# A four-layer tower on one core: final rows written by the experts, logits from parts, bf16 one-hot slot tables, and a shorter threshold search

### What is the reference?

```python
h = tok_ref(x, emb, alpha, beta)
h = h + rwkv_ref(layernorm(h), W, U, ..., Wk, Wv, Wr, Wo)
h = h + L0_ffn_ref(layernorm(h), Wr, br, W1, b1, W2, b2)
h = h + L1_attn_ref(layernorm(h), w_q, w_k, w_v, w_o)
h = h + L1_ffn_ref(layernorm(h), Wg, W1, W2)

def L0_ffn_ref(x, ...):              # E = 8, K = 2, HID = 512
    logits = x @ Wr + br             # top 2, softmax over the two
    out = sum of gate * (relu(x @ W1[e] + b1[e]) @ W2[e] + b2[e])

def L1_ffn_ref(x, Wg, W1, W2):
    probs = softmax(xt @ Wg)
    _, top_idx = top_k(probs.T, T // E)          # per expert
    sel = ...at[expert, top_idx].set(True)
    tok2exp = where(assigned, argmax(masked), argmax(probs))
    out = gate[:, None] * (gelu(xt @ W1[e]) @ W2[e])
```

### What was edited?

1. The L1 experts write final rows. The gathered row is 513 long (normalised x, h, gate); VectorE computes gate x result + h, and the scatter goes to the output itself. `combine_top1` goes.
2. `route` goes. `attention_out` takes the statistics of each half sequence as its rows are made, and ScalarE normalises. The L1 logits are the sum of a part made in `combine_project` and a part made in `attention_out`, by 8 further columns of the weights (w_v | Wg, and w_o | w_o Wg with the row means taken out), times the reciprocal deviation. The experts' weights are loaded in `dispatch_capacity`, which also stores the gates, one 4-byte element per row.
3. In `front` the logits are likewise an old part and a gated part, joined by four small VectorE operations; the transposes of the normalised rows go, and the block no longer waits for their stores.
4. `slot_table` is unrolled, with bf16 marks: three VectorE operations for 128 tokens, and one product with 2J columns (place in the tile, number of the tile).
5. The threshold search sums bf16 counts, and makes the next trial by one operation with two ors.
6. There are 71 and 39 tiles in place of 72 and 40.

```diff
 # front, on PE
-                if b > 0:
-                    ...
-                    route(b - 1)
+                old_logits(b)
...
+            gated_part(B - 1)
             output(B - 1)
-            route(B - 1)
 # front, on DVE
+            def join_logits(b):
+                dve.wait_ge(t_read, max(AT["L", b, 0], AT["M", b, 0]) + 1)
+                ...
+                s.step(dve.tensor_tensor(of(logits), of(logits), per_token(h_dev), ALU.mult))
+                s.step(dve.tensor_tensor(of(logits), of(logits), of(gated_logits), ALU.add))
+                s.step(dve.tensor_tensor(of(logits), of(logits), per_token(r_rstd), ALU.mult))
+                s.mark(dve.tensor_tensor(of(logits), of(logits), b_sb[:, :].unsqueeze(1).to_broadcast([P, TB, E]), ALU.add))
 # slot_table
-                    dve.tensor_tensor(by_high, count(J), of_token(high, J), ALU.is_equal).then_inc(high_marked, 1)
-                    dve.tensor_tensor(at_low[...], count(P), of_token(low, P), ALU.is_equal).then_inc(marked, 1)
-                    ...
-                    dve.tensor_tensor(by_high, by_high, of_token(number, J), ALU.mult).then_inc(marked, 1)
+            for n in range(W):
+                ...
+                dve.tensor_scalar(at_low[:, k * P:(k + 1) * P], count[:, :], low[:, n:n + 1], None, ALU.is_equal)
+                dve.tensor_scalar(at_high[:, k * 2 * J:k * 2 * J + J], count[:, 0:J], high[:, n:n + 1], number[:, 0:1], ALU.is_equal, ALU.mult)
+                last = dve.tensor_scalar(at_high[:, k * 2 * J + J:(k + 1) * 2 * J], count[:, 0:J], high[:, n:n + 1], tile_no[:, n:n + 1],
+                                         ALU.is_equal, ALU.mult)
 # experts, take_y
+                if last:
+                    x = slot(xin, c, XR, ROW)
+                    dve.scalar_tensor_tensor(out=slot(yout, c, X4, D), in0=y, scalar=x[:, 2 * D:2 * D + 1], in1=x[:, D:2 * D],
+                                             op0=ALU.mult, op1=ALU.add).then_inc(y_ready, 1)
 # attention_out, on DVE
+            for q in range(HQ):
+                ...
+                add(q)
+                statistics(q)
+                if q > 0:
+                    scale(q - 1)
+            scale(HQ - 1)
 # dispatch_capacity
+        @block.sync
+        def _(sp):
+            load_experts(sp, st, w1, w2, experts_in)
+            sp.wait_ge(gates_ready, 1)
+            sp.dma_start(rows_dram[:, 2 * D:2 * D + 1].rearrange("(n p) o -> p n o", p=P),
+                         gates[:, 0:NT].unsqueeze(2), allow_slow_non_contiguous=True).then_inc(gates_stored, 16)
...
-                pe.matmul(ps_cnt[:, 0:3], st["same"][:, :], cnt, start=True, stop=True).then_inc(summed, 1)
+                pe.matmul(ps_cnt[:, 0:3], same, cnt, start=True, stop=True).then_inc(summed, 1)
...
-                s.step(dve.tensor_tensor(level, level, raised_i, ALU.bitwise_or))
+                s.mark(dve.tensor_tensor(level, at, raised_i, ALU.bitwise_or))
                 if r < ROUNDS - 1:
-                    s.step(dve.tensor_tensor(trial, level.to_broadcast([P, 3]), st["steps"][:, 3 * r + 3:3 * r + 6],
-                                             ALU.bitwise_or))
+                    s.mark(dve.scalar_tensor_tensor(out=trial, in0=st["steps"][:, 3 * r + 3:3 * r + 6], scalar=raised_i,
+                                                    in1=at.to_broadcast([P, 3]), op0=ALU.bitwise_or, op1=ALU.bitwise_or))
+                s.wait()
 # tower
-    TILES0, TILES1 = 2 * NT + E, NT + E
+    TILES0, TILES1, ROW = 2 * NT + E - 1, NT + E - 1, 2 * D + 1
...
-            route(nc, st, "g1", a["L1_ffn_Wg"], None, xn1, a["L1_ffn_W1"], a["L1_ffn_W2"], experts1_in)
-            dispatch_capacity(nc, st)
+            dispatch_capacity(nc, st, TILES1, rows1, gates_stored, a["L1_ffn_W1"], a["L1_ffn_W2"], experts1_in)
...
-        combine_top1(nc, st, y1, out)
```

More of the change, by code:

```diff
@@ L32 @@
 LN_EPS = 1e-5
+WD = D + E
 ds = bass.ds
@@ L93, in load_experts, with front @@
                      w2[e].rearrange("(c p) n -> p c n", p=P)).then_inc(arrived, 16)
-def front(nc, st, tok_ids, emb, pos, alpha, beta, constants, decay, bonus, mix_k, mix_v, mix_r, wk, wv, wr, wo, w_router, r_bias, xn_dram):
-    h, ident, logits = st["h"], st["ident"], st["logits"]
+def front(nc, st, tok_ids, emb, pos, alpha, beta, constants, decay, bonus, mix_k, mix_v, mix_r, wk, wv, wr, wo, w_router, r_bias, rows_dram, rows_stored):
+    h, ident, logits, xr = st["h"], st["ident"], st["logits"], st["xn_out"]
     with ExitStack() as ctx:
@@ L122, in front @@
         router = small("router", C * E)
+        even_router = small("even_router", C * E)
+        neg_mean = small("neg_mean", E)
+        wo_turned = small("wo_turned", C * D)
+        out_router = small("out_router", C * E)
+        h_dev = small("h_dev", NT)
+        gated_logits = small("gated_logits", NT * E)
         b_sb = small("b", E)
         xn = small("xn", TB * D)
-        xr = small("xr", TB * D)
         xt = small("xt", 2 * C * (S + 1))
-        xrt = small("xrt", C * S)
         dif = small("dif", S)
@@ L280, in output, with small_logits, old_logits, gated_part @@
                     last.then_inc(out_ready, 1)
[L282 to L285, removed]
+            def small_logits(kind, b, left, right):
+                t = AT[kind, b, 0]
                 take_bank(t)
-                pe.wait_ge(t_read, t)
                 for n in range(TB):
                     for c in range(C):
-                        last = pe.matmul(bank(t)[:, n * E:(n + 1) * E], xrt[:, c * S + n * P:c * S + (n + 1) * P],
-                                         router[:, c * E:(c + 1) * E], start=(c == 0), stop=(c == C - 1))
+                        last = pe.matmul(bank(t)[:, n * E:(n + 1) * E], left(c, n), right(c), start=(c == 0), stop=(c == C - 1))
                 last.then_inc(t_made, 1)
+            def old_logits(b):
+                small_logits("L", b, lambda c, n: xt_of(b, c, 1, n * P, P), lambda c: router[:, c * E:(c + 1) * E])
+            def gated_part(b):
+                pe.wait_ge(gated_ready, (b + 1) * C)
+                small_logits("M", b, lambda c, n: gated[:, c * S + n * P:c * S + (n + 1) * P], lambda c: out_router[:, c * E:(c + 1) * E])
+            def turn_output_weights():
+                pe.wait_ge(later_in, 16 * (len(constants) + 2))
+                for c in range(C):
+                    last = pe.matmul(ps_o[:, CHUNK:CHUNK + E], st["ones"][:, :], router[:, c * E:(c + 1) * E], start=(c == 0), stop=(c == C - 1))
+                last.then_inc(mean_made, 1)
+                for c in range(C):
+                    for d in range(C):
+                        last = pe.transpose(ps_o[:, (c * C + d) * P:(c * C + d + 1) * P], weight(3, c, d * P, P), ident[:, :])
+                last.then_inc(wo_turning, 1)
+            def route_output_weights():
+                pe.wait_ge(even_ready, 1)
+                pe.wait_ge(wo_turned_ready, 1)
+                for c in range(C):
+                    for d in range(C):
+                        last = pe.matmul(ps_o[:, 2 * CHUNK + c * E:2 * CHUNK + (c + 1) * E], wo_turned[:, (c * C + d) * P:(c * C + d + 1) * P],
+                                         even_router[:, d * E:(d + 1) * E], start=(d == 0), stop=(d == C - 1))
+                last.then_inc(routing, 1)
             pe.wait_ge(ident_made, 2)
@@ L367, in take_turned, with take_logits @@
                     act.activation(xt_of(b, c, 1, half * CHUNK, CHUNK), bank(t), ACT.Copy).then_inc(t_read, 1)
[L369 to L375, removed]
+            def take_logits(kind, b, to):
+                t = AT[kind, b, 0]
                 act.wait_ge(t_made, t + 1)
-                act.activation(logits[:, b * TB * E:(b + 1) * TB * E], bank(t)[:, 0:TB * E], ACT.Copy).then_inc(t_read, 1)
+                act.activation(to[:, b * TB * E:(b + 1) * TB * E], bank(t)[:, 0:TB * E], ACT.Copy).then_inc(t_read, 1)
             def take_projected(b, d, i):
@@ L453, in _ @@
                         normalise_router(q)
-                    take_routed(b - 1)
+                take_logits("L", b, logits)
                 if b < B - 2:
@@ L645, in _ @@
             scale_r(HQ - 1)
+            join_logits(B - 1)
+            s.wait()
             dve.wait_ge(added, B * G)
[L647 to L650, removed]
 def first_of_max(dve, s, vals, top, eq, rev, cmax, onehot):
@@ L1000, in experts @@
         rows_ready = sem(tag + "_rows_ready")
-        x_in = [sem(f"{tag}_x_in{k}") for k in range(X4)]
+        x_in = [sem(f"{tag}_x_in{k}") for k in range(XR)]
         y_out = [sem(f"{tag}_y_out{k}") for k in range(X4)]
@@ L1064, in scatter @@
                                         in_=slot(yout, c, X4, D), in_offset=None).then_inc(y_out[c % X4], 16)
+            for stored, count in rows_stored:
+                pool.wait_ge(stored, count)
             for c in range(X4):
@@ L1071, in _ @@
                     scatter(i, c)
-            for c in range(8):
-                if c + X4 < 8:
```

(115 more changed lines are left out.)

402 lines of the change are left out of this document (157 added, 245 removed).

### What does the profiler show before the change?

The page is one execution under the profiler, slowest core; times in us unless marked ns, Lnnn a source line. Parts: engine busy times, 40 slices in busy tenths (PEclk is TensorE's granted clock), DMA queues, the critical chain, the costliest instruction groups (busy, mean ns, idle before and its releaser), DMA issues. The chain is left out here.

```text
span 1981.0 us, 30608 instructions
## 1 busy us (share of the span) xinstructions
PE 1646.2 (83%) x8710; PEld 932.4 (47%) x8720; DVE 1292.0 (65%) x2550; ACT 996.4 (50%) x1348; POOL 381.5 (19%) x645
## 2 busy tenths in 40 slices
PE   2767894479999957989999999999999996348992
PEld 1334553479999934533332332332333236338992
DVE  6799986544444443658888888887888726472222
ACT  4455543114444435637776777776777762004440
POOL 7000000015554520001111111111111100004550
PEclk9977895569999979989999999999999998558996
DMA  4000000512222247540333222222222233501225
GB/s 142 0 0 22 22 0 22 191 62 70 71 70 66 70 132 189 120 117 21 68 62 56 52 51 52 56 51 52 51 51 52 81 119 99 171 0 58 70 71 184
DMA packets 88411, 143.46 MB, mean 72 GB/s; under 512 B 19700, under 2 KB 49140, under 8 KB 88116
## 3 DMA queue, kind: packets, MB, share of 16 engines
q1 hardware_dynamic: 71208, 91.79, 18.7%
q0 software_dynamic: 17072, 50.09, 8.2%
HBM read 87.30 MB, written 48.50 MB: 69 GB/s over the span
## 5 line engine op out<-in xcount | busy, mean ns | idle before, releaser
L1985 DVE TENSOR_REDUCE mx<-at_pr 128x2 f32<-128x512 f32 x960 | 608.1, 686 | 90.6 <-PE at_pr L1873 90.6
L1952 ACT ACTIVATE at_ex<-at_pk 128x1024 f32<-128x1024 f32 x512 | 496.4, 1021 | 185.9 <-PE at_pk L1887 182.1
L1873 PE MATMUL at_pr<-at_k,at_q 96*128 96x512 bf16 x960 | 333.9, 388 | 11.3 <-issue 6.9
L1887 PE MATMUL at_pk<-at_q,at_k 108*128 108x512 bf16 x1024 | 306.0, 381 | 0.9 <-ACT at_ex L1952 0.2
L1897 PE MATMUL at_pv<-at_ex,at_v 128*32 128x512 f32 x2048 | 273.6, 606 | 0.6 <-ACT at_ex L1952 0.6
L1055 POOL DMA_INDIRECT x_xin<-xn,x_rows_now x112 | 108.3, 967 | 600.1 <-DVE x_rows_now L1133 567.4
L1098 PE MATMUL x_ph<-x_xt,x_w_now 128*128 128x128 f32 x1792 | 222.6, 278 | 0.0
L1873 PEld LDWEIGHTS at_pr<-at_k,at_q 96*128 96x128 bf16 x960 | 95.2, 99 | 254.5 <-DVE mx L1985 151.5
L1098 PEld LDWEIGHTS x_ph<-x_xt,x_w_now 128*128 128x128 f32 x1792 | 213.4, 195 | 0.1
L1107 PE MATMUL x_py<-l_w_sb,x_hidt 128*128 x896 | 211.8, 379 | 0.0
L1186 ACT ACTIVATE x_w_now<-l_w_sb 128x1024 f32 x112 | 118.2, 1057 | 150.0 <-PEq L47 132.4
(11 more groups left out here) (282 smaller groups left out, 1894.9 us busy)
## 6 DMA issues: line engine op xcount, KB each, us to landing
l_w_sb<-in_L_ffn_W SPq DMA_DIRECT2D x32, 512.0 KB, 9.1
qk_groups<-qk_parts SPq DMA_DIRECT2D x32, 384.0 KB, 4.6
at_q<-qk_groups SPq DMA_DIRECT2D x96, 128.0 KB, 4.0
at_k<-qk_groups SPq DMA_DIRECT2D x96, 128.0 KB, 5.9
c_y<-y POOLq DMA_DIRECT2D x16, 512.0 KB, 5.5
contexts<-at_raw POOLq DMA_DIRECT2D x31, 256.0 KB, 4.2
at_v<-v_all SPq DMA_DIRECT2D x16, 272.0 KB, 7.2
xn<-fr_xr SPq DMA_DIRECT2D x8, 512.0 KB, 2.8
```

The source lines that it names most:

```text
L1873: pe.matmul(ps_r[:, r * CHUNK:(r + 1) * CHUNK], qs[u][0:QROWS, j * S + t * P:j * S + (t + 1) * P], ks[u][0:QROWS, j * S + half * CHUNK:j * ...
L1887: last = pe.matmul(ps_k[:, j * CHUNK:(j + 1) * CHUNK], ks[u][:, j * S + kt * P:j * S + (kt + 1) * P], qs[u][:, j * S + half * CHUNK:j * S ...
L1952: act.activation(ex[:, at:at + 2 * CHUNK], ps_k[:, pair * 2 * CHUNK:(pair + 1) * 2 * CHUNK], ACT.Exp).then_inc(exp_done, 1)
L1985: dve.tensor_reduce(mx[:, to:to + 2], ps_r[:, r * CHUNK:(r + 1) * CHUNK] .rearrange("p (k c) -> p k c", c=KEYS), AX_X, ALU.max).then_inc(m ...
```

### How long did it take before?

| What | Value |
|---|---|
| median of 3 runs | 1984.88 us (1983.89 to 1989.13) |
| the profiled execution's own time | 1982.6 us |
| its span in the profile | 1981.0 us |
| mean granted TensorE clock | 0.893 |
| TensorE matmul / weight load busy | 1646.2 us (83%) / 932.4 us (47%) |
| VectorE busy | 1292.0 us (65%) |
| ScalarE busy | 996.4 us (50%) |
| GpSimd busy | 381.5 us (19%) |
| hardware DMA queue | 71,208 packets, 91.79 MB, 18.7% of 16 engines' span |

### What happened to the run time?

New time over old: 0.9734, so faster.

The changed kernel takes 1929.66 us (median of 4 runs, 1928.04 to 1932.69) where the kernel before took 1984.39 us (4 runs, 1976.65 to 1989.13) on the same chip. The ratio is 0.9734, with a 95% interval of 0.9711 to 0.9757. The gain is 54.7 us; the forecast was 87 us, and the measured time lies above the range of 1878 to 1922.

A forecast was written before the change was run, and what follows sets the result against it. The prediction took the kernel as stages in a row with nothing overlapping, so what leaves a stage leaves the total. Its terms, 27 + 35 + 7 + 13 + 7 + 8 - 10 = 87 us, gave 1898 us, range 1878 to 1922.

The forecast's parts named there:

- the last block: At the kernel's end, the 36 us block with TensorE idle shrinks to some 9 us of final scatters and meeting, saving 27 us.
- `route`: Between the layers, 48 us of route go, attention_out grows 13 us for statistics and scaling, saving 35 us.
- the threshold search: In dispatch_capacity, each of 15 rounds loses one fp32 pass of 0.36 us and one operation of about 0.16 us: 7 us.
- the slot tables: In slot_table, three small VectorE operations per 128 tokens replace a TensorE chain, saving 4 us in L1 and 9 in L0.
- the two tiles less: In the L0 and L1 expert stages, one tile less in each saves twice 3.7 us, put at 7 us.
- the end of `front`: At the end of front, about 8 us of VectorE's 12.81 us wait for logits goes.
- added work: Weight preparation, joins and ScalarE copies in front and combine_project cost 5 us, the gate store 5 us: 10 us in all.
- Attention kept its pace: In attention, about 670 us, the change was to alter nothing.
- The store of the gates: Beside the L1 slot table, 4096 pieces of 4 bytes take 21 us over 16 engines, mostly hidden, costing 5 us.
- feared at 100: At the first L1 gather, slow 4-byte gate stores hold it some 100 us, ending near 2000 us; slower had chance 0.03.

### Why the forecast missed: 55 us gained, 87 forecast

The forecast was 1898 us, from a gain of 27 us at the last block, 35 at `route`, 7 in the threshold search, 13 in the slot tables, 7 from the two tiles less, 8 at the end of `front`, less 10 of added work. The measured time is 1929.66 us (1984.39 before, ratio 0.9734, 0.9711 to 0.9757). The direction held, and so did the term of the last block; `route` came 5 us short.

**The main cause of the miss is the slot tables (the stages that mark each token's slot by comparisons on VectorE and multiply the marks on TensorE): they became 12.2 us slower (38.4 to 46.7 us in L0, 18.0 to 21.9 in L1) where 13 us of gain were forecast.** That is 25 us, of 32 that are missing in all. The step that failed said that three small VectorE operations per 128 tokens would replace a slow TensorE chain and be worth 4 and 9 us. It took the product as the limit, which was right for the kernel before: there the product of L0 ran 28.9 us without a pause. It did not price the three operations. It also read 9.6 us of TensorE's idle time in L1 as part of the chain; they lie ahead of the first product, which then ran 13.9 us without a pause.

The product did become cheap: TensorE's time for it in L0 fell from 28.9 to 10.5 us. But VectorE went from three operations per 512 tokens to three per 128, in L0 from 48 to 192. They start 0.16, 0.21 and 0.21 us apart, 0.58 us for 128 tokens, while the old chain took 0.45 us. TensorE then waited 1.67 us for marks before every four products. Two runs show it. With the old slot table put back alone the kernel took 1912.7 us, and the two tables, with the change of block ahead of them, were 11.4 us shorter. With one more mark of only 8 columns for every 128 tokens it took 1950.8 us, 21 us more in one run; 18.6 us of that lie in the slot tables, 0.19 us for each of the 96 operations. Each of them lasted 276 ns, against 292 ns for one of 71 columns. So the number of operations sets the time, and at these widths the columns hardly do.

The Trainium skill bears on this with its page "VectorE: DVE Perf Modes", section "The TRN2 errata — SBUF-src ops pay a fixed extra latency per instruction": each VectorE instruction on SBUF data pays a fixed extra latency, so many small tiles pay it once for each tile. The trace agrees, with 297, 293 and 276 ns at 71, 39 and 8 columns. The Trainium skill's page "Vector Engine (DVE) Microarchitecture Reference", section "Measured stream behaviour on trn2", puts the fixed part at about 75 ns per instruction after queue overlap, from operations of 1024 to 8192 columns. The steps measured here are 160 to 210 ns, and those decide.

**The end of `front`: 8 us forecast, 0.6 us found for all of `front`.** VectorE's 12.81 us wait for the logits of the first router did go, and the tail behind the last sequence's first addition fell from 26.3 to 14.5 us. The step that failed put at nothing the place where TensorE computes the new part of these logits, the one made from the gated rows: ahead of the output product that VectorE waits for. These 32 products took 6.99 us for the last sequence, and its first addition came 11.2 us later than before (350.73 and 339.50 us), 4.6 of them carried over from the sequences ahead of it. With only their place changed, behind the output product, the kernel took 1919.5 us, 10.1 us less, and the next block began at 353.8 in place of 365.2 us.

**`route`: 35 us forecast, 29.9 found.** The forecast let `route` go, 48 us, and had `attention_out` grow by 13 us to take up its statistics and scaling. `route` had taken 47.1 us, and `attention_out` grew by 17.2 us, from 33.2 to 50.4. What was left out is that the same block now stores the rows: SyncE was still issuing stores 7.5 us after ScalarE's last operation (1678.4 and 1670.9 us), at a DMA share of 0.86, and VectorE waited 11.12 us to leave the block. With the four stores of h issued in the next block the kernel took 1923.3 us, 6.4 us less; the wait was 3.31 us, and `attention_out` took 41.0 us.

**The terms that held.** The last block gave 26.3 us (27 forecast), `dispatch_capacity` with the search 7.0 (7), and the two stages of experts 6.8 (7). Attention kept its pace, as forecast, though it takes 743.9 us and not the 670 that the forecast put down.

**The added work.** The store of the gates, 4096 pieces of 4 bytes, was priced at 5 us and feared at 100. It cost nothing that the trace shows: it landed 22.0 us after its issue at 1732.3 us (21 us were estimated), and the first gather went out at 1764.1 us, when VectorE's row numbers were ready. `combine_project` became 7.3 us longer, where it was to share 5 us with `front`. The trace shows ScalarE waiting 5.79 us there for a copy of q and k (2.47 us before), and TensorE at the low clock for some products behind it (0.56 from 863 to 870 us, 1.00 in the like stretch before). With the old slot table put back alone the wait was 2.66 us and the stage 6.2 us shorter, with nothing in it edited. In all four kernels with the new slot table the wait was 4.69 us or more, and in the three with the old one 3.03 us or less. So the slot tables may cost 6 us here as well, beyond their own stages; by what path stays open.

With the old slot table, the new logits' products behind the output product and the stores of h in the next block, all in one kernel, the time was 1891.5 us on another chip, where the kernel before took 1980.6. The three savings add within their intervals (0.0178 of the time before at once, 0.0185 one by one). These 89 us are close to the 87 of the forecast, but that is luck: the 13 us of the slot tables are not among them (the two take 56.3 us, 56.4 before). In their place `front` gave 11.9 us where 8 were forecast, `route` with `attention_out` 38.2 where 35 were, and the added work shows as 2.4 us in `combine_project` where 10 were put down in all.

### What carries over to other kernels?

When a change makes one engine's part cheaper by giving another engine more operations, price those operations by their number times the starting distance of similar ones in the trace, and compare that with the pace of the old limit. New work that was "moved" stands somewhere in an engine's or a queue's order: look at what waits behind it there, as with the gated logits ahead of the output product and the stores at the end of a block.

### What did the runs show of the hardware?

A VectorE comparison of 8, 39 or 71 bf16 columns with one per-token scalar, times a second, lasts 276, 293 or 297 ns, and the next operation starts 0.19, 0.20 or 0.21 us after it. A comparison of 128 columns with one scalar lasts 246 ns, and the next starts 0.16 us after it. So the wider operation with one scalar is the cheaper one; whether the second scalar or the multiplication makes the other dearer was not separated.

The same 32 products of 8 columns took 6.99 us right after TensorE had idled 22.5 us, and 3.63 us behind the output product. The view by stretch of the changed kernel gives them the granted clock 0.50, which is the lower level of 1.2 GHz; in the kernel with the products behind, it is 1.00, 2.4 GHz:

```profile
340.00:347.00 7.00, 6.69 (x32) 6.69 (x32) 0.26 (x1) 0.00 (x0) 0.00 (x0) 0.50 0.00 0
```

```profile
342.00:346.50 4.50, 4.32 (x36) 4.12 (x35) 3.16 (x10) 0.14 (x2) 0.00 (x0) 1.00 0.00 0
```

So these small products, placed first after an idle stretch, ran at the lower clock, and the large product behind them began 6.84 us later (347.15 and 340.31 us). It gained no speed by that: it took 8.72 us behind them and 8.64 us in front of them.
